# Two graph layers: early products at a lag of ten tiles, another order of degrees, renumbering and fetches

**Profiler page.** How to read it: one execution, slowest core, us unless ns; L and a number is a source line. 1 busy time by engine, 2 the same in 40 slices (tenths; PEclk the granted TensorE clock), 3 DMA queues, 4 the chain that set the end, 5 groups by cost and what they waited for, 6 DMA issues and landing times. The chain is left out here.

```text
span 946.7 us, 9322 instructions
## 1 busy us (share of the span) xinstructions
PE 863.6 (91%) x3077; PEld 561.0 (59%) x3077; DVE 666.8 (70%) x730; ACT 478.9 (51%) x663; POOL 311.8 (33%) x419
## 2 busy tenths in 40 slices
PE   6999999999999879998887889889789999999992
PEld 2545665777778657776665657557566444444441
DVE  6799999999989868996499797797797601111212
ACT  4322133242443558776999679678697112222322
POOL 3100000021010100004125444453534567777773
PEclk9999999999999989999999899889899999999996
DMA  9876766655546778787434566565575789999972
GB/s 332 307 281 239 264 218 244 222 177 189 211 154 224 290 264 295 291 335 270 153 133 166 157 188 165 181 210 161 156 237 169 232 265 362 340 350 339 346 256 61
DMA packets 55663, 223.37 MB, mean 236 GB/s; under 512 B 7616, under 2 KB 16704, under 8 KB 36672
## 3 DMA queue, kind: packets, MB, share of 16 engines
q1 hardware_dynamic: 43456, 207.63, 61.9%
q0 software_dynamic: 6784, 12.60, 4.9%
q10 hardware_dynamic: 5376, 2.56, 0.9%
HBM read 185.01 MB, written 37.75 MB: 235 GB/s over the span
## 5 line engine op out<-in xcount | busy, mean ns | idle before, releaser
L666 ACT ACTIVATE a_hi<-ring 128x2048 fp32r<-128x2048 f32 x64 | 122.1, 1913 | 131.0 <-PE psum L434 73.1
L413 PE MATMUL psum<-ring,h 128*128 128x512 f32 x384 | 167.3, 592 | 0.0
L741 ACT ACTIVATE rows<-psum,neg_sq 128x1024 f32<-128x1024 f32 x128 | 139.9, 1104 | 43.3 <-PE psum L534 43.1
L887 DVE TENSOR_TENSOR a_lo<-ring,a_hi 128x2048 fp32r<-128x2048 f32 x64 | 146.1, 2287 | 14.5 <-ACT a_hi L666 14.1
L1290 POOL DMA_INDIRECT gathered<-scaled_features,idx_now x128 | 123.5, 965 | 43.8 <-issue 37.5
L881 DVE TENSOR_TENSOR acc<-acc,ring 128x2048 f32<-128x2048 f32 x56 | 131.2, 2343 | 5.2
L413 PE MATMUL psum<-ring,feat_a 128*128 128x512 f32 x288 | 129.3, 601 | 0.0
L413 PEld LDWEIGHTS psum<-ring,h 128*128 128x128 f32 x384 | 72.0, 190 | 86.1 <-issue 85.8
L425 PE MATMUL psum<-a_hi,feat_b_hi 128*128 128x512 f32 x256 | 105.0, 410 | 4.4 <-ACT a_hi L666 2.3
L1190 POOL TENSOR_TENSOR pow_out<-pow_in,neg_half 128x8 f32<-128x8 f32 x8 | 19.0, 2374 | 264.7 <-DVE pow_in L939 264.7
L749 ACT ACTIVATE psum<-z_half 128x1024 f32<-128x1024 f32 x96 | 98.7, 1028 | 14.6 <-PE psum L546 2.5
(11 more groups left out here) (135 smaller groups left out, 1127.0 us busy)
## 6 DMA issues: line engine op xcount, KB each, us to landing
ring<-in_at SPq DMA_DIRECT2D x148, 1024.0 KB, 4.9
early_tiles<-in_at SPq DMA_DIRECT2D x32, 512.0 KB, 5.3
rows_a<-rows SPq DMA_DIRECT2D x32, 512.0 KB, 3.7
rows_b<-rows SPq DMA_DIRECT2D x32, 512.0 KB, 3.5
x_sb<-in_x SPq DMA_DIRECT2D x8, 256.0 KB, 7.9
scaled_features<-h POOLq DMA_DIRECT2D x8, 256.0 KB, 2.8
gathered<-scaled_features,idx_now POOLq DMA_INDIRECT x128, 5.2
out<-out_sb ACTq DMA_DIRECT2D x8, 256.0 KB, 5.5
```

The lines of the kernel that those rows point to most:

```text
L413: last = nc.tensor.matmul(psum[:, bank, :], feat[:, s * K + k, :], slot(n)[:, k, :], start=(first and k == 0), stop=(final and k == K - 1))
L666: nc.scalar.activation(a_parts2[0][:, m % 2], slot(n), ACT.Copy).then_inc(hi_ready, 1)
L741: nc.scalar.activation(rows[t % ROW_SLOTS][:, q * 2 * CHUNK:(q + 1) * 2 * CHUNK], pair_banks(at), ACT.Identity, scale=2.0, bias=neg_sq[:, ...
L887: return nc.vector.tensor_tensor(a_parts2[1][:, m % 2], slot(n), a_parts2[0][:, m % 2].bitcast(F32), ALU.subtract)
```

**Starting point.**

| what | before |
|---|---|
| time, median of 3 runs | 948.28 us (947.61 to 948.87) |
| profiled execution, its own time | 948.5 us |
| its span | 946.7 us |
| PE busy | 863.6 us (91%) |
| DVE busy | 666.8 us (70%) |
| ACT busy | 478.9 us (51%) |
| POOL busy | 311.8 us (33%) |
| mean granted clock of TensorE | 0.968 |
| share of the span on the chain that ended last: the gather of neighbours on POOL | 13% |
| the stretch 590 to 620 us: PE, DVE, ACT, POOL busy, granted clock | 25.71, 23.25, 22.04, 15.25 us, 0.89 |

**Task.**

```python
h = relu(layernorm(x))
x = x + relu((A_prime / A_prime.sum(1)[:, None]) @ h @ W.T + b)     # A_prime = alpha*adj + (1-alpha)*I
h = relu(layernorm(x))
d = 1 / sqrt(adj.sum(-1))
z = leaky_relu(d[:, None] * (adj @ (d[:, None] * h)) @ W1 + b1)
d2 = max(sq[:, None] + sq[None, :] - 2 * z @ z.T, 0)
S = exp(-sqrt(d2 + 1e-10) / 2), kept where it is among the 4 largest of its row
A2 = S + adj
e = 1 / sqrt(A2.sum(-1))
x = x + e[:, None] * (A2 @ (e[:, None] * h)) @ W2 + b2
```

**Change tried.** Early products lag by ten tiles instead of eight, and so do the loads of their tiles; in the loop over the tiles one is made behind each tile from the eleventh on, six follow right after the loop, and the last four stand ahead of the last group's block. VectorE sums the degrees of the group before behind the second tile of a group, not behind the third; ScalarE computes its similarities behind the second tile, not the third. GpSimd renumbers the group before ahead of the first fetch of a group, not behind it, and scales between the two fetches, not behind both; the last group is renumbered by VectorE. At the entry the PSUM pairs rotate over three bank pairs from the first pair on (before: over two in the first tile), the zeroing of banks 2 and 3 stands ahead of the second pair made, and ScalarE seeds earlier and in another order.

```diff
@@ -44,6 +44,7 @@
 ROW_SLOTS = 3
 SEGMENTS = 64
 TWO_STEP = 2
+EARLY_LAG = 10
 PICKED = 3
 TOP = 8
 LN_EPS = 1e-5
@@ -250,6 +251,7 @@
         cand_in = [sem(f"cand_in{m}") for m in range(TWO_STEP)]
         pos_found = sem("pos_found")
         near_found = sem("near_found")
+        d2_ready = sem("d2_ready")
         rows_stored = [sem(f"rows_stored{m}") for m in range(TWO_STEP)]
         row_free = sem("row_free")
         dist_wanted = sem("dist_wanted")
@@ -314,7 +316,7 @@
         pair_no = {tq: n for n, tq in enumerate(pairs)}


-        pair_bank = [4 + 2 * (n % 2) if n < PAIRS else (2, 4, 6)[n % 3] for n in range(len(pairs))]
+        pair_bank = [(4, 6, 2)[n % 3] for n in range(len(pairs))]
         held, pair_before = {}, []
         for n, bank in enumerate(pair_bank):
             pair_before.append(held.get(bank))
@@ -325,7 +327,7 @@
         for n in range(len(pairs)):
             if n in pair_after and pairs[pair_after[n]][1] != PICKED:
                 seeds.append(pair_after[n])
-            if n == PAIRS - 1:
+            if n == 0:
                 seeds += unheld
         seed_no = {n: m for m, n in enumerate(seeds)}

@@ -384,12 +386,12 @@
             for t in range(TILES):
                 if by_segments(t):
                     store_row(t)
-                if t >= 2 * K:
-                    load_tile(t - K)
+                if t >= EARLY_LAG:
+                    load_tile(t - EARLY_LAG + TILE_SLOTS)
+            for e in range(TILES - EARLY_LAG + TILE_SLOTS, TILES):
+                load_tile(e)
             for n in range(THIRD_AT + SLOTS, THIRD_AT + GROUPS):
                 load(n)
-            for e in range(TILES - TILE_SLOTS, TILES):
-                load_tile(e)
             for n in range(THIRD_AT + GROUPS, len(BLOCKS)):
                 load(n)

@@ -545,6 +547,13 @@

             nc.tensor.matmul(psum[:, 4, :], zeros[:, 0:P], zeros[:, :], start=True, stop=False,
                              skip_group_check=True).then_inc(banks_open, 1)
+            def early_product(e):
+
+                i, k = divmod(e, K)
+                pe.wait_ge(feat_c_ready, i + 1)
+                pe.wait_ge(tile_in[k], (i + 1) * DMA)
+                early(k, h1[:, e, :])
+
             turn_z(CHUNKS - 2)
             weigh2(CHUNKS - 1)
             sum_squares(CHUNKS - 2)
@@ -553,6 +562,11 @@
             pe.wait_ge(q_done, CHUNKS - 1)
             pair(0, 0)
             sum_squares(CHUNKS - 1)
+            pe.wait_ge(z_done, CHUNKS + 1)
+            pe.wait_ge(w_used, 2 * CHUNKS + 1)
+            for b in (2, 3):
+                last = nc.tensor.matmul(psum[:, b, :], zeros[:, 0:P], zeros[:, :], start=True, stop=False, skip_group_check=True)
+            last.then_inc(banks_open, 1)
             pair(0, 3)
             pe.wait_ge(z_done, CHUNKS)
             pe.wait_ge(q_done, CHUNKS)
@@ -560,17 +574,14 @@
             pe.wait_ge(z_done, CHUNKS + 1)
             pe.wait_ge(q_done, CHUNKS + 1)
             pair(0, 2)
-            for b in (0, 1, 2, 3):
-                last = nc.tensor.matmul(psum[:, b, :], zeros[:, 0:P], zeros[:, :], start=True, stop=False, skip_group_check=True)
-            last.then_inc(banks_open, 1)
+            for b in range(EARLY):
+                nc.tensor.matmul(psum[:, b, :], zeros[:, 0:P], zeros[:, :], start=True, stop=False, skip_group_check=True)
             for t in range(1, TILES):
                 i, k = divmod(t, K)
                 for q in range(PAIRS):
                     pair(t, q)
-                if i >= 2:
-                    pe.wait_ge(tile_in[k], (i - 1) * DMA)
-                    pe.wait_ge(feat_c_ready, i - 1)
-                    early(k, h1[:, t - 2 * K, :])
+                if t >= EARLY_LAG:
+                    early_product(t - EARLY_LAG)

             def turn_near(c):

@@ -584,19 +595,15 @@
                 pe.wait_ge(y3_ready, c + 2)
                 weights(c + 2 * CHUNKS, w2).then_inc(w_ready, 1)

-            def late_early(i):
-
-                pe.wait_ge(feat_c_ready, i + 1)
-                for k in range(K):
-                    pe.wait_ge(tile_in[k], (i + 1) * DMA)
-                    early(k, h1[:, i * K + k, :])
-
+            for e in range(TILES - EARLY_LAG, TILES - K):
+                early_product(e)
             pe.wait_ge(pair_free, TILES * PAIRS)
             done = 0
             for i, (c, g) in enumerate(THIRD):
                 if c == EARLY:
-                    if g >= GROUPS - 2:
-                        late_early(g)
+                    if g == GROUPS - 1:
+                        for e in range(TILES - K, TILES):
+                            early_product(e)
                     pe.wait_ge(feat_c_ready, g + 1)
                 if g == 0 and c >= EARLY + STREAM_BANKS:
                     pe.wait_ge(y_kept, c - STREAM_BANKS + 1)
@@ -770,19 +777,17 @@
             upper_z(CHUNKS - 2)
             upper_norm(CHUNKS - 2)
             upper_z(CHUNKS - 1)
+            squares(CHUNKS - 1)
             row_pair(0, 0)
-            seed(0, 1)
             upper_norm(CHUNKS - 1)
-            row_pair(0, 3)
-            seed(0, 2)
-            squares(CHUNKS - 1)
-            row_pair(0, 1)
-            seed_after(0, 1)
-            row_pair(0, 2)
-            seed_after(0, 2)
+            wait_apart(act, q_done, CHUNKS + 1)
+            seed_after(0, 0)
             act.wait_ge(banks_open, 2)
             for n in unheld:
                 seed(*pairs[n])
+            for q in (3, 1, 2):
+                row_pair(0, q)
+                seed_after(0, q)

             def similarities(i):

@@ -796,7 +801,7 @@
                 for q in range(PAIRS):
                     row_pair(t, q)
                     seed_after(t, q)
-                if k == 2 and i >= 1:
+                if k == 1 and i >= 1:
                     similarities(i - 1)
             similarities(GROUPS - 1)

@@ -1109,10 +1114,10 @@
             def search(i):
                 segments(i * K)
                 whole_row(i * K + 1)
+                if i > 0:
+                    degrees(i - 1)
                 segments(i * K + 2)
                 candidates(i * K)
-                if i > 0:
-                    degrees(i - 1)
                 whole_row(i * K + 3)
                 candidates(i * K + 2)
                 dve.drain()
@@ -1128,8 +1133,37 @@
                 dve.drain()
                 nc.vector.tensor_tensor(sim_deg[:, :], sim_sum[:, :], tiles(deg, i), ALU.add).then_inc(deg2_wanted, 1)

+            def number(i):
+
+                dve.drain()
+                pos = idx8[:, 0:K:2, 0:NEAR]
+
+                def one_of(v, j):
+                    return v[:, :, j:j + 1].to_broadcast([P, TWO_STEP, NEAR])
+
+                nc.vector.tensor_copy(seg_num[:, :, :], seg_idx[:, i % 2, :, 0:NEAR])
+                dve.drain()
+                nc.vector.tensor_scalar(seg_num[:, :, :], seg_num[:, :, :], float(SEG), None, ALU.mult)
+                dve.drain()
+                nc.vector.tensor_tensor(seg_step[:, :, 1:NEAR], seg_num[:, :, 1:NEAR], seg_num[:, :, 0:NEAR - 1], ALU.subtract)
+                nc.vector.tensor_copy(near_at[:, :, :], pos)
+                dve.drain()
+                nc.vector.tensor_scalar(seg_step[:, :, 1:NEAR], seg_step[:, :, 1:NEAR], -float(SEG), None, ALU.add)
+                nc.vector.tensor_tensor(near_at[:, :, :], near_at[:, :, :], one_of(seg_num, 0), ALU.add)
+                for j in range(1, NEAR):
+                    dve.drain()
+                    nc.vector.tensor_scalar(near_step[:, :, :], pos, float(j * SEG), None, ALU.is_ge)
+                    dve.drain()
+                    nc.vector.tensor_tensor(near_step[:, :, :], near_step[:, :, :], one_of(seg_step, j), ALU.mult)
+                    dve.drain()
+                    nc.vector.tensor_tensor(near_at[:, :, :], near_at[:, :, :], near_step[:, :, :], ALU.add)
+                dve.drain()
+                nc.vector.tensor_copy(tiles(near, i)[:, 0:K:2], near_at[:, :, :]).then_inc(near_found, 1)
+
             for i in range(GROUPS):
                 search(i)
+            dve.wait_ge(near_found, GROUPS - 1)
+            number(GROUPS - 1)
             degrees(GROUPS - 1)


@@ -1209,8 +1243,8 @@
             def scaled(i):

                 pool.wait_ge(deg2_wanted, i + 1)
-                nc.gpsimd.tensor_tensor(tiles(d2_col, i), sim_deg[:, :], neg_half[:, 0:K], ALU.pow)
-                pool.drain()
+                nc.gpsimd.tensor_tensor(tiles(d2_col, i), sim_deg[:, :], neg_half[:, 0:K], ALU.pow).then_inc(d2_ready, 1)
+                wait_apart(pool, d2_ready, i + 1)
                 nc.gpsimd.tensor_tensor(tiles(h1, i), tiles(h1, i), over_features(tiles(d2_col, i)),
                                         ALU.mult).then_inc(feat_c_ready, 1)
                 wait_apart(pool, feat_c_ready, i + 1)
@@ -1269,15 +1303,13 @@
             for i in range(GROUPS):
                 if i >= 1:
                     roots(i - 1)
+                    number(i - 1)
```

(7 more changed lines are left out.)

**Predicted.** VectorE was taken to bound the similarity stage at 32.0 us a group against about 36.5 before; some 4.2 us in each of six groups, 25 us, less 1 to 2 us for late fetches, gave 924 us, range 916 to 936.

**Outcome.** Change in run time: -3.3%.

The changed kernel takes 917.93 us (median of 4 runs, 915.15 to 919.67) against 948.58 us of the kernel before, measured beside it. The ratio is 0.9669, 95% interval 0.9651 to 0.9688. The profiled execution has a span of 916.7 us, 30.0 less than before.

What follows compares the result with a forecast made beforehand.

Steps and rivals of the forecast that it cites:

- TensorE should not wait for the features.: TensorE's early products, similarity stage: six waits for features GpSimd scales, 28.0 us in all, should vanish.
- VectorE then bounds, at 32.0 us a group, with 1 to 2 us for late fetches.: Similarity stage after the change: VectorE needs 32.0 us a group, TensorE and ScalarE 30.8; late fetches take 1 to 2 us.
- The period before is about 36.5 us.: Group period before the change: 30.8 us of work, 4.7 of wait, 1 for the lower clock behind it.
- Some 4.2 us in each of six groups, 25 us.: Similarity stage: gain from the old period down to VectorE's bound, before 1 to 2 us off for late fetches.
- The wait is taken away twice over: TensorE's wait for scaled features: scaling starts from degrees summed after the second tile; the product asks two tiles (15 us) later.
- Two more early products fall into time in which TensorE runs ahead.: Two more early products, 3.5 us of TensorE, fall where TensorE runs ahead of VectorE.
- The gather chain moves forward whole, the last renumbering and the entry are about 1 us either way.: GpSimd's gather, ending last, moves forward whole with the last group; last renumbering and entry order: about 1 us either way.
- The strongest way to the other side: Renumbering ahead of the fetch and scaling between fetches make VectorE wait over 5 us a group for candidates: about 955 us.

**Why the prediction was right in its direction, and where its terms were off.**

The main cause of the 30.7 us: in the kernel before, four engines formed a closed loop, once per group. TensorE held the next row tiles back until GpSimd had scaled the features of an earlier group; ScalarE's rows, VectorE's search, and GpSimd's fetches and scaling came behind it in turn. That loop took 37.38 us a group. Three parts of the change cut it: the early products ask later (lag), degrees and scaling come earlier (order), and GpSimd waits on a semaphore where it drained, between the power of the degrees and the scaling. TensorE's six stops, 28.0 us in all, are gone, VectorE's period fell to 33.04 us, and six groups gave back 26.4 of the 30.0 us of span. The experiments show that the cuts overlap. The semaphore alone, in the kernel before, took it from 949.7 to 928.6 us. All of the change without the semaphore took 919.3 us; with the lag back at eight it took 917.0, with the old order at lag ten 921.5, and with both back 930.1 us. The lag alone and the order alone, each beside the drain, were not run.

Point by point:

- "TensorE should not wait for the features." Right: 28.0 us became none.
- "VectorE then bounds, at 32.0 us a group, with 1 to 2 us for late fetches." Right in kind and close in size: undisturbed groups took 32.24 to 32.27 us. The fetches came late in two groups of six (2.1 and 1.8 us); the prediction's 1 to 2 us was meant for the whole stage, so it was 2 to 3 us short.
- "The period before is about 36.5 us." Too low; this is the term that was mis-sized. It had 1 us for the low clock behind each stop. Behind the stop that ended at 597.45 us, the distance from the product to the next was 607.56 - 597.45 = 10.11 us, against 7.71 us undisturbed: 2.4 us lost, not 1. Behind the six stops the loss was 1.7 to 2.4 us, 2.0 in the mean, and 30.8 + 4.7 + 2.0 = 37.5 us fits the 37.38 measured. With 37.38 for 36.5 us, six groups give 5.3 us more.
- "Some 4.2 us in each of six groups, 25 us." The prediction's own terms, 36.5 less 32.0, give 4.5 us a group, 1.8 us more over six. Against these 7.1 us stand some 2.5 us more of late fetches, and 1.5 us since an undisturbed group takes 32.25 us, not 32.0. So 26.4 us came from the groups where about 23.5 were forecast. The rest of the 6 us by which the forecast of 924 us was too high are 2.3 us ahead of the third group, which no run puts down to a part of the change, and 1.4 us at the end; 924 us is itself 0.8 us less than 948.3 - 23.5. (In the kernel before with the semaphore alone, the third group began 3.4 us earlier than without it, though nothing had changed ahead of it.)
- "The wait is taken away twice over", by order and by lag. Three times: the third cut, the semaphore between power and scaling, was in the diff, and the prediction passed over it. By itself it took 21.1 us off the kernel before. That the forecast did not suffer was luck: the cuts do not add up, and with the other two in place it is worth 1.4 us by the medians (919.3 against 917.9 us), which is within the noise.
- "Two more early products fall into time in which TensorE runs ahead." Right: TensorE begins them at 703.9 us, 15 us ahead of VectorE's last candidates, and waits for no features there. What can cost time is another part of the edit, the four products behind these, which need the seventh group's features and now stand right behind the last tile. With the old order at lag ten, TensorE stood 13.4 us there for features scaled late, and its blocks, not the gather, set the end: 921.5 us. With the old order at lag eight it stood there 7.8 us.
- "The gather chain moves forward whole, the last renumbering and the entry are about 1 us either way." The chain from the last candidates to the end shrank by 1.4 us. With the entry alone put back the kernel took 918.4 us: no effect to be measured.
- The strongest way to the other side, candidates over 5 us late in each group, did not come: the longest such wait was 2.1 us.

What the clock did, by windows of the kernel before (TensorE idle; the first work behind the stop; then undisturbed), columns: length, busy us of each engine with instructions, granted clock of TensorE, DMA share, GB/s:

```profile
core 0: us, PE busy (x) PEld busy (x) DVE busy (x) ACT busy (x) POOL busy (x), PEclk, DMA share, GB/s
593.10:597.40 4.30, 0.06 (x1) 0.00 (x0) 4.30 (x1) 3.28 (x4) 1.73 (x2) 0.77 0.93 358
597.45:601.85 4.40, 4.40 (x6) 2.15 (x7) 3.79 (x8) 0.00 (x0) 3.38 (x2) 0.50 0.24 77
601.85:607.50 5.65, 5.65 (x25) 4.63 (x24) 2.54 (x4) 3.95 (x4) 2.17 (x4) 0.97 0.49 96
607.56:615.27 7.71, 7.71 (x32) 5.64 (x31) 5.02 (x3) 7.30 (x8) 2.53 (x5) 1.00 0.60 166
```

TensorE stood 4.3 us and then worked 4.4 us at a granted clock of 0.50, the lower of its two levels (1.2 of 2.4 GHz), before it was back at the higher one. The Trainium skill, "TensorE: Matmul & The Clock Gate", "What's actually happening", names the same two levels, the lower one for an engine that has been idle; the trace agrees. A stop here costs its length and about half of the slow stretch behind it.

**What to carry to other kernels.**

Where an idle time recurs once per round, follow it round the whole loop of engines before pricing it: several links can be the one to shorten, and their gains do not add, so price each alone and then all together. Count a stop of TensorE with what follows it at the lower clock (here stops of 4.3 to 6.1 us cost 1.7 to 2.4 us more each). Look at every `issue` gap (idle time for which the profile shows no releaser) on such a loop, even of an engine that is 33% busy: a `drain` of 2.0 to 4.0 us on GpSimd, once a group, cost 21 us of the kernel.

**What the runs showed of the hardware.**

A GpSimd drain can be cheap or dear, and the dear ones stand behind transfers that GpSimd has just issued. In the kernel before, GpSimd from its timeline: behind four indirect fetches, and at the end, where no fetch had been issued for over 11 us.

```profile
609.51 0.95 POOL L1234 DMA_INDIRECT work<-rows_a,seg_at  x1 [0.30 <-issue]
610.46 0.20 POOL L1246 CAST seg_num<-seg_idx 128x8 f32<-128x8 uint32 x1
615.23 0.26 POOL L1248 TENSOR_SCALAR seg_num<-seg_num 128x8 f32<-128x8 f32 x1 [4.57 <-issue]
615.64 0.20 POOL L1250 TENSOR_TENSOR seg_step<-seg_num 128x6 f32<-128x6 f32 x1 [0.16 <-issue]
```

```profile
754.05 1.01 POOL L1212 TENSOR_TENSOR d_col<-sim_deg,neg_half 128x4 f32<-128x4 f32 x1 [0.77 <-DVE sim_deg L1129]
755.30 1.04 POOL L1214 TENSOR_TENSOR h<-h,d_col 128x512 f32<-128x512 f32 x1 [0.24 <-issue]
```

The first drain behind a fetch costs 4.57 us, the next ones 0.16 us, though VectorE's long pass (614.76 to 619.18 us) runs beside them; the drain at the end costs 0.24 us. In between lie 0.92 us in the changed kernel, some 10 us behind the last fetch, and 1.95 us right behind the last store of scaled features. So a long VectorE pass is not enough to hold a drain. In the kernel before, the first instruction behind such a drain begins 3.1 to 5.1 us after the last fetch was issued. That the drain waits for the fetches themselves fits this but was not tested by a run, and the price varies at one and the same place: in the changed kernel with the drain, two groups paid only about 0.5 us and another 2.95, and in the changed kernel with the old order the first drain behind the fetches cost 1.75 to 5.73 us. The Trainium skill, "DMA: Bandwidth & Descriptors", "SWDGE vs HWDGE vs iDMA", says that GpSimd's own cores compute the descriptors of the transfers it issues; no run here tells whether the drain waits for that or for the data. The semaphore instead of the drain took 0.18 us in every group.

A shorter stop need not lower the clock. With the semaphore alone in the kernel before, TensorE stopped 1.94 us ahead of 553.14, 1.97 us ahead of 587.85 and 1.94 us ahead of 620.84 us; windows of the 4.4 us behind each:

```profile
553.14:557.54 4.40, 4.40 (x8) 2.17 (x9) 3.73 (x7) 1.39 (x2) 0.97 (x2) 0.61 0.79 290
587.85:592.25 4.40, 4.40 (x16) 2.97 (x17) 3.79 (x8) 2.29 (x3) 1.07 (x2) 1.00 0.88 305
620.84:625.24 4.40, 4.40 (x9) 2.35 (x10) 3.79 (x8) 1.39 (x2) 1.05 (x2) 0.61 0.82 294
```

The stops are alike, and in the 7.5 to 8.2 us of work ahead of each the granted clock was 1.00, yet the granted clock behind them was 0.61, 1.00 and 0.61; behind the next two, also of 1.94 us, it was 0.61 and 1.00. What decides between the two is not shown. The group from 592.15 us, behind the stop that kept the clock, took 33.01 us, the other four between the third and the eighth 34.3 to 35.3 us.

The new late candidates come with the new order, not with the lag. VectorE's waits for them are 4.1 us with the whole change, 4.1 with the lag back at eight, and 5.7 with the drain back, but nothing with the old order at either lag, though at lag ten the groups follow each other as fast (period 32.76 us). In the new order the store of the scaled features, 256 KB, is issued just ahead of the second fetch; whether it delays the fetch was not tested.
